# A graph network on one core: VectorE reads a batch's block numbers and ranked blocks as one register row, one batch ahead

## The diff under test

`step_block` is replaced by `batch_row`: for each batch a row of `ROW_REGS` = 12 integers in partition 0, eight block numbers, then the ranked blocks `k` and `last` of that batch (two are padding). It is the first row of a tile `lines`, in whose partition 32 the tile numbers stand that SP reads. DVE reads a batch's row with one load (eight registers in e0, twelve in e1, e2 and e3) in the middle of the batch before: between add(6) with what follows it and add(7) in the softmax stages, between `one_hot` and add(2) in the plain ones. In the first three batches of a turn the loaded values are used as they are; what the fourth loads goes into registers that are kept over the turn's branch (`kept`), and the next turn's first batch copies them with `snap`. The loads at the head of a batch go.

```diff
--- before.py
+++ after.py
@@ -42,6 +42,8 @@
 NO_NODE = 1 << 24
 LAG = 8
 IN_LOOP = (BATCHES - LAG) // 2
+ROW_REGS = 12
+TILE_LINE = 32
 REFINES = 3
 STEPS2 = 5 + 3 * REFINES
 BIG = 1e30
@@ -190,8 +192,9 @@
         src_idx = sb(top, "src_idx", [P, STEPS], I32)
         dst_loc = sb(top, "dst_loc", [P, STEPS])
         cutoff = sb(top, "cutoff", [P, STEPS])
-        step_block = sb(top, "step_block", [1, STEPS], I32)
-        step_tile = sb(top, "step_tile", [1, STEPS], I32)
+        lines = sb(top, "lines", [P, BATCHES * ROW_REGS], I32)
+        batch_row = lines[0:1, :].rearrange("p (n c) -> p n c", c=ROW_REGS)
+        step_tile = lines[TILE_LINE:TILE_LINE + 1, 0:BATCHES * G]
         ranked = sb(top, "ranked", [1, NB], I32)
         ranked_full = sb(top, "ranked_full", [1, NB], I32)
         same_first = sb(top, "same_first", [P, BATCHES + 1])
@@ -287,6 +290,7 @@
                     v.memset(key[:, 0:1], -1.0)
                     v.memset(where[:, STEPS:], -1.0)
                     v.memset(key[:, 1 + STEPS:], 0.0)
+                    v.memset(batch_row[:, :, :], 0)
                     step(v.memset(last_key[:, 0:1], -1.0))
 
                     dve.wait_ge(dst_in, 16)
@@ -330,10 +334,17 @@
                     dve.wait_ge(idx_dve, now)
                     for g in range(GROUPS):
                         v.tensor_scalar(pick[:, g, :], tile_k[:, :], prep_("tile")[:, g:g + 1], None, ALU.is_equal)
-                    v.tensor_scalar(step_tile[:, :], tile_k[0:1, :], float(TILES - 1), None, ALU.min)
-                    v.tensor_scalar(halves(step_block), banks[0:1, 0:2, 0:HALF], 1.0, 0.0, ALU.subtract, ALU.max)
+                    v.tensor_scalar(step_tile, tile_k[TILE_LINE:TILE_LINE + 1, 0:BATCHES * G], float(TILES - 1), None, ALU.min)
+                    for h in range(2):
+                        first, end = h * HALF // G, min((h + 1) * HALF // G, BATCHES)
+                        v.tensor_scalar(batch_row[:, first:end, 0:G], banks[0:1, h, 0:(end - first) * G].rearrange("p (n q) -> p n q", q=G),
+                                        1.0, 0.0, ALU.subtract, ALU.max)
                     v.tensor_scalar(ranked[:, :], banks[0:1, 4, 0:NB], 1.0, None, ALU.subtract)
                     v.tensor_scalar(ranked_full[:, :], banks[0:1, 4, 0:NB], 1.0, float(NB - 2), ALU.subtract, ALU.min)
+                    by_rank = banks[0:1, 4, 0:IN_LOOP].unsqueeze(2).broadcast_to([1, IN_LOOP, 2])
+                    for c, first in ((0, LAG), (1, LAG + 2)):
+                        turns_of = batch_row[:, first:BATCHES, G + c].rearrange("p (k u) -> p k u", u=2)
+                        v.tensor_scalar(turns_of, by_rank[:, 0:(BATCHES - first) // 2, :], 1.0, None, ALU.subtract)
                     v.tensor_scalar(halves(block), banks[:, 0:2, 0:HALF], 1.0, None, ALU.subtract)
 
                     dve.wait_ge(wgt_in, 16)
@@ -725,8 +736,38 @@
         def load_blocks(engine, n):
 
             return nc.values_load_multi_w_load_instructions(
-                step_block[0:1, bass.ds(n * G, G)], engines=[engine], min_val=0, max_val=NB - 1,
+                batch_row[0:1, bass.ds(n, 1), 0:G].squeeze(1), engines=[engine], min_val=0, max_val=NB - 1,
                 skip_runtime_bounds_check_because="clamped when they were made")[1]
+
+        class RowAhead:
+
+            def __init__(self, tag, count):
+                self.count = count
+                self.kept = [nc.vector.alloc_register(f"{tag}_ahead{q}") for q in range(count)]
+                self.loaded = None
+                self.read_kept(0)
+
+            def read_kept(self, n):
+                nc.vector.load(self.kept, batch_row[0:1, bass.ds(n, 1), 0:self.count].squeeze(1))
+
+            def of_turn(self, r):
+                if r == 0:
+                    return [nc.vector.snap(c, min_val=0, max_val=NB - 1) for c in self.kept]
+                return self.loaded
+
+            def read(self, n, r):
+                if not inside(n):
+                    return
+                if r == RING - 1:
+                    self.read_kept(n)
+                else:
+                    self.loaded = nc.values_load_multi_w_load_instructions(
+                        batch_row[0:1, bass.ds(n, 1), 0:self.count].squeeze(1), engines=[DVE_ENGINE], min_val=0, max_val=NB - 1,
+                        skip_runtime_bounds_check_because="clamped when they were made")[1]
+
+            def end(self):
+                for c in self.kept:
+                    nc.vector.free_register(c)
 
         def load_ranked(engine, k):
 
@@ -1245,12 +1286,10 @@
                         def batch(j, r, k=None, last=None):
                             u, un = r, (r + 1) % RING
                             more, still = inside(j + 1), inside(j + 2)
-                            blocks = load_blocks(DVE_ENGINE, j)
+                            blocks = ahead.of_turn(r)
                             even = r % 2 == 0
-                            if k is not None:
-                                b = load_ranked(DVE_ENGINE, k)
-                            if last is not None and not even:
-                                b_last = load_ranked(DVE_ENGINE, last)
+                            if not many:
+                                b, b_last = blocks[G], blocks[G + 1]
 
                             def add(q):
                                 add_tile(dve, j, q, blocks[q], summed_tile, added, sum_w)
@@ -1298,17 +1337,21 @@
                             add(6)
                             if many and more:
                                 weigh(j + 1, un, 1)
+                            ahead.read(j + 1, r)
                             if k is not None and not even:
                                 node.dve_refine(dve, k, 1)
                             add(7)
                             if still:
                                 tile_maxima(j + 2, r % 2)
 
+                        ahead = RowAhead(tag, G if many else ROW_REGS)
                         if many:
                             turns(nc, DVE_ENGINE, batch)
                         else:
                             node.dve_start(dve)
                             node_turns(nc, DVE_ENGINE, batch)
+                        ahead.end()
+                        if not many:
                             for k in range(IN_LOOP - 1, NB):
                                 b = load_ranked(DVE_ENGINE, k)
                                 if k >= IN_LOOP:
@@ -1374,7 +1417,7 @@
                             def load(n, u):
 
                                 tiles = nc.values_load_multi_w_load_instructions(
-                                    step_tile[0:1, bass.ds(n * G, G)], engines=[SP_ENGINE], min_val=0, max_val=TILES - 1,
+                                    step_tile[:, bass.ds(n * G, G)], engines=[SP_ENGINE], min_val=0, max_val=TILES - 1,
                                     skip_runtime_bounds_check_because="clamped when they were made")[1]
                                 sp.wait_ge(scaled_ready, n + 1)
                                 sp.sem_inc(carriers, 1)
@@ -1588,10 +1631,9 @@
 
                         def batch(j, u, k=None, last=None):
                             un, u2 = (u + 1) % RING, (u + 2) % RING
-                            blocks = load_blocks(DVE_ENGINE, j)
+                            blocks = ahead.of_turn(u)
                             first, second = k is not None and u % 2 == 0, k is not None and u % 2 == 1
-                            if k is not None and (second or not filtered):
-                                b = load_ranked(DVE_ENGINE, k)
+                            b = blocks[G]
 
                             def add(q):
                                 add_tile(dve, j, q, blocks[q], summed_tile, added, width)
@@ -1608,6 +1650,7 @@
                                 node.dve_add(dve, k, b)
                             if inside(j + 1):
                                 one_hot(j + 1, un)
+                            ahead.read(j + 1, u)
                             add(2)
                             if filtered and second:
                                 node.dve_stats(dve, k, b)
@@ -1631,7 +1674,9 @@
                             add(6)
                             add(7)
 
+                        ahead = RowAhead(tag, ROW_REGS)
                         node_turns(nc, DVE_ENGINE, batch)
+                        ahead.end()
                         if filtered:
                             node.dve_row(dve, IN_LOOP - 1)
                             for k in range(IN_LOOP, NB):
```

## The program it belongs to

```python
# layer 0: attention over edges and self loops, 8 heads, softmax over the edges of a destination, then a feed-forward part with batch norms
alpha = leaky_relu(s[src] + s[dst], 0.2); e = exp(alpha - segment_max(alpha, dst)[dst])
attn = segment_sum(Vh[src] * (e / denom[dst]), dst)
# layer 1: filtered messages
agg = segment_sum(h[src] * (rbf @ W_r2m.T + b_r2m) * C[:, None], dst)
# layer 2: attention with one head, logits with an edge term
out = relu(segment_sum(h[src] * a, dst))
# layer 3: plain sum with degree normalisation
agg = segment_sum((x @ W)[src] * norm, dst)
```

## Baseline

| what | value |
|---|---|
| median of 3 runs | 5203.55 us (5202.39 to 5203.79) |
| profiled execution | 5196.4 us |
| its span (first to last instruction) | 5194.5 us |
| busy: PE, DVE, ACT, POOL | 3675.7, 3420.4, 1930.0, 3302.8 us |
| mean granted TensorE clock | 0.76 |

### Profiler output for the unedited kernel

One profiled execution on the slowest core, in us unless ns is written; L12 is line 12 of the kernel. 1 busy time (PEld: TensorE's weight loads), 2 busy tenths in 40 slices (PEclk: granted clock), 3 DMA queues, 4 the chain that ended last, 5 costly groups with the idle time before them and its releaser, 6 DMA issues. The chain is left out here.

```text
span 5194.5 us, 86274 instructions
## 1 busy us (share of the span) xinstructions
PE 3675.7 (71%) x13832; PEld 2593.6 (50%) x13833; DVE 3420.4 (66%) x9751; ACT 1930.0 (37%) x5438; POOL 3302.8 (64%) x3432
## 2 busy tenths in 40 slices
PE   7777777777798666666666588788878655555555
PEld 4455555555564555555555355555555444444444
DVE  6588888888843477777777467777777644444444
ACT  1366666666553511111111266666666300000000
POOL 0277777777300277777777576666666477777776
PEclk9877777777898777777777676766676677777777
DMA  3244444444210244444444233333333233333333
GB/s 95 65 128 126 126 126 126 126 126 126 82 32 0 82 121 115 111 112 114 112 111 114 68 107 104 102 101 102 100 102 102 69 108 111 112 111 112 111 112 100
DMA packets 345758, 533.31 MB, mean 103 GB/s; under 512 B 84200, under 2 KB 237899, under 8 KB 345675
## 3 DMA queue, kind: packets, MB, share of 16 engines
q0 software_dynamic: 146432, 386.15, 26.8%
q1 hardware_dynamic: 192187, 139.83, 9.4%
q10 hardware_dynamic: 7056, 6.48, 0.4%
HBM read 502.55 MB, written 29.61 MB: 102 GB/s over the span
## 5 line engine op out<-in xcount | busy, mean ns | idle before, releaser
L708 POOL DMA_INDIRECT e_rows<-table,e_stage x3328 | 3263.5, 981 | 1547.8 <-issue 1357.6
L753 PE MATMUL banks<-e_rows,e_hot 128*128 128x273 f32 (+2 forms) x4992 | 1693.4, 479 | 738.9 <-DMA e_rows<-table,e_stage 449.1
L760 DVE TENSOR_TENSOR acc<-acc,banks 128x273 f32 (+3 forms) x3328 | 1297.1, 390 | 772.1 <-PE banks L753 583.2
L753 PEld LDWEIGHTS banks<-e_rows,e_hot 128*128 128x128 f32 x4992 | 1112.3, 257 | 1010.7 <-issue 503.2
L753 PE MATMUL banks<-e_rows,e_weighted_hot 128*128 128x257 f32 x1664 | 684.4, 548 | 21.4 <-ACT e_weighted_hot L911 18.3
L875 ACT ACTIVATE e_apart<-const,dst_loc 128x128 bf16<-128x128 f32 x1664 | 507.2, 389 | 0.1
L719 ACT COPY e_stage<-src_idx 128x8 int32 (+1 forms) x416 | 79.5, 194 | 1009.1 <-DMA e_rows<-table,e_stage 986.9
L753 PEld LDWEIGHTS banks<-e_rows,e_weighted_hot 128*128 128x128 f32 x1664 | 387.7, 261 | 120.9 <-issue 31.5
L1566 DVE TENSOR_TENSOR e_rows<-e_rows,banks 128x384 f32<-128x384 f32 (+1 forms) x416 | 154.1, 411 | 170.8 <-DMA e_rows<-table,e_stage 145.0
L911 ACT ACTIVATE e_weighted_hot<-e_hot,e_weight 128x128 f32<-128x128 f32 x832 | 254.4, 388 | 16.4 <-ACT e_weight L906 14.7
L1198 DVE TENSOR_TENSOR e_rows<-e_rows,banks 128x1024 f32<-128x1024 f32 x208 | 252.4, 1214 | 0.0
(11 more groups left out here) (295 smaller groups left out, 5194.3 us busy)
## 6 DMA issues: line engine op xcount, KB each, us to landing
e_edge_in<-in_edge_attr SPq DMA_DIRECT2D x832, 80.0 KB
e_rows<-table,e_stage POOLq DMA_INDIRECT x3328, 2.7
e_node_rows<-node_line SPq DMA_DIRECT2D x104, 256.0 KB, 3.3
table<-n_row SPq DMA_DIRECT2D x49, 132.0 KB, 1.7
table<-fn_row ACTq DMA_DIRECT2D x49, 129.0 KB, 2.5
X<-in_x SPq DMA_DIRECT2D x1, 6272.0 KB, 22.8
values<-table SPq DMA_DIRECT2D x49, 128.0 KB, 2.0
table<-gn_row SPq DMA_DIRECT2D x49, 128.0 KB
```

What stands on the lines that cost most here:

```text
L708: nc.gpsimd.indirect_dma_start(out=rows[:, u, q, 0:width], out_offset=None, in_=table, in_offset=bass.IndirectOffsetOnAxis(ap=stage[:, u, ...
L753: nc.tensor.matmul(banks[:, 2 + q % 4, 0:width], onehot, rows, start=True, stop=True).then_inc(summed_tile, 1)
L760: nc.vector.tensor_tensor(at, at, banks[:, 2 + q % 4, 0:width], ALU.add).then_inc(added, 1)
```

## Expected

POOL's gathers set the pace, a floor of 10.01 us a batch; only e0 and e2 could gain. Preparation 0.5, e0 -49, e1 +31, e2 -21 sum to -38.5 us: 5165 us on the median, range 5095 to 5235.

## Timing with the edit

Faster: a run takes 1.5% less time than it did.

The changed kernel takes **5126.5 us**, the median of 4 runs (5125.33 to 5128.77), against 5202.97 us for the kernel before beside it (4 runs, 5202.37 to 5203.79): ratio 0.9853, 95% interval 0.9836 to 0.9871, so 76.5 us faster. The forecast was 5165 us: right in sign and within its range, but half of the gain was missed.

The account below looks back on a forecast made before the run.

Parts of the forecast that it names:

- e0: Edge stage e0: freed heads save 0.52 us a batch, -54 us; PE takes a tenth: -49 us, bounds 0 and -82.
- e1: Edge stage e1: moved DVE operations hold gathers longer, +0.30 us a batch, +31 us, bounds -107 and +147.
- e2: Edge stage e2: heads -3.9, middle load +2.6 us a turn; PE takes a third: -21 us, bounds +68 and -103.
- e3: Edge stage e3: POOL works back to back at its floor of 10.01 us a batch, so nothing to win: 0.
- the price of the copies: First batch of a turn: eight MOVEs at about 70 ns each, +0.56 us against -0.66 in e0; 0 in e1.
- e1, third and fourth batch: Gather delays in e1: the third, an even batch, wraps for +0.6 us; the fourth, odd, gains +0.30 us.
- Twelve registers: DVE's load of twelve registers from SBUF: 763 ns, at 41 ns per register beyond eight; bounds 0.60 and 1.2 us.
- Preparation: Before the stages: two halves, two short strided writes and a memset for one write, +0.5 us (0 to 2).
- B: Rival, chance 0.13: e1 locks into a bad phase, costing 88 us; 5233 us. As a delay: e1's gather meeting L1592.
- C: Rival, chance 0.12: in e0 and e2 the gap turns into waits for PE at low clock; 5201 us.
- D: Rival, chance 0.04: copies unfused and twelve-register loads above 1.2 us, costing e2 and e0; 5373 us.
- A: Rival, chance 0.13: kind phase in e1 (-12), e2's middle load hides; 5077 us. As a delay: e1's gather meeting L1616.

Follow-up runs that it names:

- single-stage run: DVE reads ahead in one stage alone, the others loading at the head, against the kernel before: e0 5145.24, e1 5207.16, e2 5172.98 us.

## Review

### Why the prediction was right, and where it was wrong

- **What bounds the kernel** was right: POOL's pace, with DVE's heads behind it in e0 and e2, nothing in e3, and give-back in e1. Every single-stage run has the sign that was forecast, e1's with an interval that begins at no change. But the gain was twice the forecast.
- **The step that failed: the price of the copies at a turn's first batch.** The prediction took "eight MOVEs of 36 ns, with the sequencer's spacing about 70 ns each, an assumption", and from that for e1 "branch and copies stay, 0". They are one fused operation of 189 to 226 ns. So e1's first L1616 did move, by 0.5 us (its gap from 1.06 to 0.56), and its two gathers lost 1.20 us of delay a turn that the forecast had kept, 31 us in 26 turns. Putting the load back in this one batch returned 22 us of the stage, where e1's error is 24. The forecast's lower bound, 36 ns for each MOVE "alone", did not hold: eight of them would be 288 ns, and all twelve copies took at most 226.
- **e1, third and fourth batch**: in the third A wrapped as forecast (+0.65 against +0.6), but B rose by 0.72 where the forecast had 0. Its own rule, that B's delay "is set by their distance", was applied to the odd batches alone: in this even one L1616 went earlier without L1592, the distance grew by 0.71, and B with it. The fourth was 0.44 lower than forecast; why wasn't traced. That these two errors, +0.77 and -0.44 a turn, half cancel is luck, and without them e1 would have come out near 0.
- **e0**: -54 against -49, two errors that nearly cancel. The heads gave 2.69 us a turn, 0.67 a batch or 70 us in all, where 0.52 a batch was counted (the first batch again, and 0.73 instead of 0.66 in the others); of that 16 us did not reach the stage, nearly a quarter, where a tenth was allowed for PE. The load under the long `weigh` did hide: no new wait stands there.
- **e2: a right total from wrong parts.** The heads gave 4.98 us a turn, 1.25 a batch, against 3.9 and 0.98. The load in the middle added 2.33 us a turn to DVE's idle time between add(6) and add(7) (3.71 in all against 1.38), 0.58 a batch, where 0.65 was forecast. Of the difference, 0.67 a batch, only 0.20 reached the stage: the allowance of a third for PE was too small, and L1184's wait for PE grew from 12.0 to 40.6 us. Against the spread of some 10 us between traces of the same e2, a match to 0.3 us is luck. Moving the load in odd batches then shortened the stage by 0.51 us a batch, more than the 0.41 of idle time that it took away behind add(6); whether the clock gave the rest stays open.
- **Twelve registers**: 850 ns against 763, and 0.93 to 1.25 us where SP's DMA overlaps. But for the longest, inside the bounds of 0.60 and 1.2. The load in the middle is hidden in e0 and e1.
- **Preparation**: +0.9 us at the first gather against +0.5; outside the stages as a whole the span lost 2.5 us, which the forecast had not.
- **The rivals**: B did not come (its point was +0.57 a batch in e1; +0.07 came). C did not in e0, where POOL's wait for PE fell to 5.7 us; in e2 it came in part (L1184 above). D did not: no load above 1.25 us in the changed kernel. A, the kinder phase, is the neighbour of what happened: it came halfway, e1 +7 between A's -12 and the forecast's +31, while e2 fell as the forecast and not as A had it.

### What to carry to other kernels

A register load at the head of a batch is free only where a long operation already issued covers it; the same single load at the batch's end was worth 9 us and in its middle 76, and in e2's odd batches, moved on to where DVE waits for PE anyway, 50 more. Price the sequencer's small operations from rows that have them in the same form, since a run of copies may come out as one operation. And where gathers on GpSimd run beside long DVE operations with two SBUF operands, shifting DVE's program only redraws the delays, while taking such an operation off DVE removes its share; an operand in PSUM leaves gathers alone in e0 and e3.

### What the runs showed of the hardware

- **Register loads from SBUF go in steps, not by the register** (DVE): one 309 ns, eight 598, nine 843, ten 1068, twelve 850. Groups of four and single ones at 0.22 to 0.29 us each after the first would give this; that is inferred, not tested with other counts.
- **Copies of registers are fused**: eight or twelve in 189 to 226 ns.
- **A register load is longer while SP issues a DMA**: of DVE's 104 loads of twelve registers in e2, the 44 with SP's L870 (0.3 us) inside took 0.93 to 1.25 us; of the 60 others two took over 0.87, and all are 0.85 once the load is moved. It is a coincidence in time; SP's DMA alone was not moved.
- **A gather is held by a DVE operation with two SBUF operands** and ends 0.82 us after it; a reduction of the same length with one operand holds none, nor does the same operation with one operand in PSUM (e3's L1592, e0's L1239). The Trainium skill (SBUF — State Buffer, SBUF: two separate sides) has the pair of ports that DVE and GpSimd share locked for the whole of such an operation, and this trace agrees: 110 us of delays in e1 with two such operations a batch, 62 with one.
- **Once held, gathers keep step with the operation that held them**: they ask every 1.25 us from its end, so what the next such operation costs is its distance from it, less a multiple of 1.25 us.
